# A linear-attention and ternary-FFN block: loads, squares and own norms of the prefix reordered, and a shorter last part of the output

**Trace summary.** The page is one execution under the profiler, slowest core; times in us unless marked ns, Lnnn a source line. Parts: engine busy times, 40 slices in busy tenths (PEclk is TensorE's granted clock), DMA queues, the critical chain, the costliest instruction groups (busy, mean ns, idle before and its releaser), DMA issues.

```text
span 425.1 us, 5207 instructions; the slowest of 8 cores (415.5 to 425.1 us)
## 1 busy us (share of the span) xinstructions
PE 398.6 (94%) x1891; PEld 304.5 (72%) x1891; DVE 262.1 (62%) x381; ACT 223.6 (53%) x387; POOL 87.7 (21%) x122
## 2 busy tenths in 40 slices
PE   8998799999997999959999399999899999999994
PEld 7886688888786888848788288888688864444454
DVE  3478873778785884937785545887732642333473
ACT  4594859886767777737655545443511442223300
POOL 1099713305325223123200100000000400000021
PEclk9999699999998999979999699999899999999998
DMA  8999253305573502151530260325000000000011
GB/s 197 303 264 292 81 150 99 101 0 139 159 212 111 221 1 100 49 213 42 191 148 1 80 219 0 103 96 197 2 0 2 0 2 2 1 0 2 0 51 49
DMA packets 12410, 41.24 MB, mean 97 GB/s; under 512 B 1376, under 2 KB 1632, under 8 KB 12256
## 3 DMA queue, kind: packets, MB, share of 16 engines
q1 hardware_dynamic: 12384, 40.90, 30.5%
HBM read 39.85 MB, written 1.05 MB: 96 GB/s over the span
## 4 chain that ended last, share of the span: by engine, by line
PE 54%; DMA 7%; DVE 7%; ACT 4%; issue 3%; SPq 1%; POOLq 0%; POOL 0%; ACTq 0%
PE work L491 21%; PE state L491 13%; PE state L733 13%; PE work L740 6%; DMA rows<-x_rows 4%; DVE codes L1146 2%; DMA stage_s<-w_ffn 2%; DVE below L1144 1%; DMA stage_c<-w_ffn 1%; PE state L740 1%; ACT t L847 1%; ACT magnitudes L906 1%; DVE x_odd L1107 1%; PE work L706 1%; DVE kv L1255 1%
## 5 line engine op out<-in xcount | busy, mean ns | idle before, releaser
L491 PE MATMUL state<-kv_parts 128*128 128x512 f32 x336 | 84.9, 398 | 1.4 <-DVE kv_parts L1063 1.4
L491 PEld LDWEIGHTS state<-kv_parts 128*128 128x128 f32 x336 | 63.9, 193 | 15.5 <-DVE kv_parts L1063 2.0
L1063 DVE TENSOR_TENSOR kv_parts<-t,kv_parts 128x512 fp32r<-128x512 f32 x56 | 49.3, 890 | 27.7 <-ACT kv_parts L854 24.1
L733 PE MATMUL state<-yT,codes 128*128 128x512 f16 (+1 forms) x352 | 57.4, 321 | 0.0
L733 PEld LDWEIGHTS state<-yT,codes 128*128 128x128 fp8e4 x352 | 29.2, 98 | 26.3
L1397 POOL TENSOR_SCALAR ln<-ln 128x1 f32<-128x1 f32 x8 | 3.0, 372 | 164.9 <-DVE ln L1274 85.0
L847 ACT ACTIVATE t<-t,rest 128x512 f32<-128x512 f32 x33 | 23.7, 719 | 24.3 <-DVE t L1122 24.3
L491 PE MATMUL work<-w_t,x_odd 128*128 128x512 f32 x144 | 36.4, 395 | 0.0
L491 PE MATMUL work<-w_kv,x_even 128*128 128x512 f32 x138 | 35.8, 410 | 0.2 <-ACT of_p_p L865 0.2
L491 PEld LDWEIGHTS work<-w_kv,x_even 128*128 128x128 f32 x138 | 27.4, 200 | 6.5 <-ACT of_p_p L865 0.7
L491 PEld LDWEIGHTS work<-w_t,x_odd 128*128 128x128 f32 x144 | 27.7, 193 | 6.0
(11 more groups left out here) (159 smaller groups left out, 676.3 us busy)
## 6 DMA issues: line engine op xcount, KB each, us to landing
rows<-x_rows SPq DMA_DIRECT2D x14, 512.0 KB, 6.0
x_raw<-x_pairs SPq DMA_DIRECT2D x12, 512.0 KB, 5.8
stage_r<-w_ffn SPq DMA_DIRECT2D x10, 512.0 KB, 7.3
stage_e<-w_ffn SPq DMA_DIRECT2D x8, 512.0 KB, 4.5
stage_s<-w_ffn SPq DMA_DIRECT2D x8, 512.0 KB, 3.8
stage_c<-w_ffn SPq DMA_DIRECT2D x8, 512.0 KB, 3.9
late<-w_late SPq DMA_DIRECT2D x6, 512.0 KB, 5.2
raw_vk<-w_vk SPq DMA_DIRECT2D x8, 256.0 KB, 7.8
```

The costliest lines, as they stand in the source:

```text
L491: mm = pe.matmul(dst, lhs(a), rhs(b), start=start and n == 0, stop=stop and n == 2, skip_group_check=True)
L733: mm = pe.matmul(dst[:, cols], codes[:, which * ET + t, k * P:(k + 1) * P], yT[:, part, k, cols], start=part == 0 and k == 0, stop=part == ...
L1063: dve.tensor_tensor(parts_of(use, 1), slot32(use)[:, 0:cols], parts_of(use, 0).bitcast(F32), ALU.subtract).then_inc(lo_ready, 1)
```

**Old kernel.**

| what | value |
|---|---|
| median of 3 runs | 428.12 us (425.41 to 428.43) |
| profiled execution, its own time | 426.94 us |
| its span, slowest core (core 5) | 425.1 us |
| spans of the other cores | 415.5 to 420.8 us |
| PE busy | 398.6 us (94%), 1891 matmuls |
| DVE, ACT, POOL busy | 262.1, 223.6, 87.7 us |
| mean granted TensorE clock, core 5 / median of the dies | 0.964 / 0.978 and 0.972 |

**Task.**

```python
xn = rms_norm(x)                                  # x: 4096 tokens x 512
q, k, v = silu(xn @ Wq.T), silu(xn @ Wk.T), silu(xn @ Wv.T)
g = sigmoid(xn @ Wg.T)
# causal linear attention, scanned over blocks of 64 tokens:
#   o_t = tril(q_t k_t^T) v_t + q_t kv ;  kv = kv + k_t^T v_t
attn = (o * g) @ Wp.T
x = layernorm(x + attn)
# ternary weights: scale = mean|W|, W_q = clip(round(W / scale), -1, 1) * scale
h = silu(x @ up_q.T) * (x @ gate_q.T)             # 2048 wide
out = layernorm(x + h @ down_q.T)
```

**Patch.** Rows of x are loaded three pairs ahead (two before), with the loads of rows 4 and 5 and of x 2 put into the start. ScalarE squares rows between the first quarter and the split of x in each pair. In the last pair the core's own rows are loaded and squared earlier, own x is split inside the pair, and the diagonals of the own norms are made ahead of the last codes. The sums of pieces are spread so that no pair has two pieces of the streaming slot. GpSimd makes the norms of pair 1 between the steps of the combined weights. DVE splits the state and the scores ahead of Wp. At the end the last tile is cut 384 + 128 columns instead of 256 + 256, the epsilon is added on DVE instead of GpSimd, and centring and scaling are one operation where DVE does them. The diff, uncut:

```diff
--- before.py
+++ after.py
@@ -43,7 +43,7 @@
 XO, WQ, WG, WP = 0, 2, 4, 6
 LATE = 8
 
-LAST_HALVES = [slice(0, D // 2), slice(D // 2, D)]
+LAST_PARTS = [slice(0, D - P), slice(D - P, D)]
 
 ROW_SCALE = 64.0
 H_SCALE = 8.0
@@ -134,8 +134,8 @@
          + [(8, 0), (9, 1), (10, 2), (11, 3), (14, 0), (15, 1), (12, 4), (13, 5), (8, 4), (9, 5)]
          + [(t, STREAM) for t in range(2 * PER_MAT + 1, PIECES)]
          + [(t, STREAM + 1 + t % 2) for t in range(2 * PER_MAT, PIECES)])
-SUMS = {0: [0, 1, 16], 1: [2, 3, 4], 2: [5, 6, 7], 3: [17], 4: [8, 9], 5: [10, 11], 6: [14, 15], 7: [12, 13], 8: [18, 19],
-        9: [20, 21], 10: [22], 11: [23]}
+SUMS = {0: [0, 1, 2, 16], 1: [3, 4, 17], 2: [5, 6, 7], 3: [18], 4: [8, 9], 5: [10, 11], 6: [14, 15, 19], 7: [12, 13], 8: [20],
+        9: [21], 10: [22], 11: [23]}
 CODES = {3: [0, 1], 4: [2, 3], 5: [4, 5], 6: [6, 7], 8: [12, 13], 9: [10, 11], 10: [14, 15], 11: [8, 9]}
 LATE_CODES = list(range(2 * PER_MAT, PIECES))
 SUM_ORDER = [t for q in range(PAIRS) for t in SUMS[q]]
@@ -443,23 +443,25 @@
         sp.wait_ge(firstlo_ready, KT)
         for n in range(RESIDENT, RESIDENT + 2):
             load_piece(n)
-        sp.wait_ge(wlo_ready, 2 * KT)
+        load_rows(4)
+        load_x(2)
+        load_rows(5)
+        sp.wait_ge(bank_full, len(EARLY))
+        load_piece(STREAM)
         sp.wait_ge(traw_ready, 4)
         for n in range(RESIDENT + 2, RESIDENT + 4):
             load_piece(n)
-        sp.wait_ge(bank_full, len(EARLY))
-        load_piece(STREAM)
         for q in range(PAIRS):
-            if q + 2 < PAIRS:
+            if 0 < q and q + 3 < PAIRS:
+                load_rows(q + 5)
+            if 0 < q and q + 2 < PAIRS:
                 load_x(q + 2)
-                load_rows(q + 4)
             if q == PAIRS - 2:
+                sp.wait_ge(xlo_ready, 2 * (PAIRS - 1))
+                sp.dma_start(rows_own[:], x_own_rows).then_inc(rows_own_loaded, 16)
                 sp.wait_ge(ssq_ready, PREFIX)
                 for n in range(2):
                     load_late(XO + n)
-            if q == PAIRS - 1:
-                sp.wait_ge(xlo_ready, 2 * (PAIRS - 1))
-                sp.dma_start(rows_own[:], x_own_rows).then_inc(rows_own_loaded, 16)
             for n in loads_at(q):
                 load_piece(n)
         for n in range(2):
@@ -478,7 +480,7 @@
         for tt in range(TT - 1):
             sp.wait_ge(out_ready, tt + 1)
             sp.dma_start(out[tt], y32[:, tt, :]).then_inc(out_stored, 16)
-        for done, half in zip(((out_ready, TT), (last_half_ready, 1)), LAST_HALVES):
+        for done, half in zip(((out_ready, TT), (last_half_ready, 1)), LAST_PARTS):
             sp.wait_ge(*done)
             sp.dma_start(out[TT - 1][:, half], y32[:, TT - 1, half]).then_inc(out_stored, 16)
         sp.wait_ge(out_stored, 16 * (TT + 1))
@@ -770,9 +772,9 @@
                 if tt == 0:
                     pe.wait_ge(hlo_ready, t + 1)
                 contract(t, work[tt][:], tt)
-        for dst, half in zip(LAST_BANKS, LAST_HALVES):
+        for dst, half in zip(LAST_BANKS, LAST_PARTS):
             for t in range(ET):
-                contract(t, dst[:, 0:D // 2], TT - 1, half)
+                contract(t, dst[:, 0:half.stop - half.start], TT - 1, half)
 
     @block.scalar
     def _(act):
@@ -787,7 +789,7 @@
             wait_late(act, n)
             ks = slice(2 * (n % 2), 2 * (n % 2) + 2)
             if n < WQ:
-                act.wait_ge(piece_coded, len(CODE_ORDER) - len(LATE_CODES))
+                act.wait_ge(piece_coded, max(coded(t) for t, slot in LOADS if slot < RESIDENT and last_load(t) == LOADS.index((t, slot))))
                 dst = x_own[:, 0, ks, :]
             elif n < WP:
                 act.wait_ge(product_done, product(PAIRS - 1, "P4"))
@@ -897,11 +899,13 @@
         def sum_piece(t):
             wait_piece(act, first_load(t))
             act.wait_ge(abs_done, summed(t) - 1)
+            if summed(t) == PIECES:
+                act.wait_ge(ssq_own_ready, TT)
             act.activation(magnitudes[:], slot_of_piece(LOADS[first_load(t)][1]), ACT.Abs, accum_out=asum[:, t:t + 1]).then_inc(abs_done, 1)
 
         def square_own(t):
             act.wait_ge(rows_own_loaded, 16)
-            act.wait_ge(abs_done, PIECES)
+            act.wait_ge(abs_done, PIECES - 1)
             act.wait_ge(ssq_own_ready, t)
             act.activation(magnitudes[:, 0:D], rows_own[:, t, :], ACT.Square, accum_out=ssq_own[:, t:t + 1]).then_inc(ssq_own_ready, 1)
 
@@ -917,9 +921,11 @@
         for use in SPLIT[:2]:
             function_of(use)
         square_x(0)
-        for use in SPLIT[2:2 * FIRST]:
+        for use in SPLIT[2:2 + FIRST]:
             function_of(use)
         square_x(1)
+        for use in SPLIT[2 + FIRST:2 * FIRST]:
+            function_of(use)
         function_of(PLAIN[0])
         function_of(PLAIN[1])
         sum_piece(SUMS[0][0])
@@ -939,33 +945,32 @@
                 high_of(q - 1, K_B)
             silu_of(q, K_A)
             high_of(q, K_A)
+            if q + 2 < PAIRS:
+                square_x(q + 2)
             if q + 1 < PAIRS:
                 split_x(q + 1)
+            else:
+                for t in range(TT // 2):
+                    square_own(t)
             keep(q, "P6", of_p6)
             if q + 1 < PAIRS:
                 split_combined(q + 1)
-            if q + 2 < PAIRS:
-                square_x(q + 2)
-            if q == PAIRS - 1:
-                for t in SUMS[q]:
-                    sum_piece(t)
+            else:
+                for t in range(TT // 2, TT):
+                    square_own(t)
+                act.wait_ge(ssq_own_ready, TT)
+                split_late(XO)
             keep(q, "P5", of_p1_p5)
-            if q < PAIRS - 1:
-                sum_piece(SUMS[q][0])
+            for t in SUMS[q][:1]:
+                sum_piece(t)
             silu_of(q, V_B)
             high_of(q, V_B)
+            for t in SUMS[q][1:]:
+                sum_piece(t)
             if q == PAIRS - 1:
-                for t in range(TT):
-                    square_own(t)
-                act.wait_ge(ssq_own_ready, TT)
-            else:
-                for t in SUMS[q][1:]:
-                    sum_piece(t)
+                split_late(XO + 1)
             silu_of(q, V_A)
             high_of(q, V_A)
-            if q == PAIRS - 1:
-                for n in range(2):
-                    split_late(XO + n)
         silu_of(PAIRS - 1, K_B)
         high_of(PAIRS - 1, K_B)
         split_late(WQ)
@@ -1019,8 +1024,8 @@
             act.activation(hT[:, 0, t, :], h32[:], ACT.Copy).then_inc(hhi_ready, 1)
 
 
-        last = y32[:, TT - 1, LAST_HALVES[1]]
-        act.wait_ge(centred, TT)
+        last = y32[:, TT - 1, LAST_PARTS[1]]
+        act.wait_ge(centred, 1)
         act.wait_ge(rstd2_ready, TT)
         act.activation(last, last, ACT.Copy, scale=rstd2[:, TT - 1:TT]).then_inc(last_half_ready, 1)
 
@@ -1202,18 +1207,20 @@
             add_up(q, V_B)
             if q + 1 < PAIRS:
                 low_combined(q + 1)
+            if q == PAIRS - 1:
+                dve.wait_ge(consts_ready, 4)
+                dve.wait_ge(rms_own_ready, 1)
+                dve.wait_ge(abs_done, PIECES)
+                for t in range(TT):
+                    dve.tensor_scalar(diagonals[:, t, :], ident[:], rms_own[:, t:t + 1], None, ALU.mult).then_inc(diagonal_ready, 1)
+                low_late(XO)
             for t in CODES.get(q, [])[1:]:
                 code_piece(t)
             low_part(quarters(q)[V_B])
             for m in SUMMED_IN:
                 if SUMMED_IN[m] == q:
                     sum_of_mat(m)
-        for n in range(2):
-            low_late(XO + n)
-        dve.wait_ge(consts_ready, 3)
-        dve.wait_ge(rms_own_ready, 1)
-        for t in range(TT):
-            dve.tensor_scalar(diagonals[:, t, :], ident[:], rms_own[:, t:t + 1], None, ALU.mult).then_inc(diagonal_ready, 1)
+        low_late(XO + 1)
         add_up(PAIRS - 1, K_B)
         low_part(quarters(PAIRS - 1)[V_A])
         low_part(quarters(PAIRS - 1)[K_B])
@@ -1246,15 +1253,14 @@
             scale_bank(("g", m))
             if m < KT - 1:
                 code_piece(LATE_CODES[m + 5])
-        ffn_scales()
-        for n in range(2):
-            low_late(WP + n)
-
         for t in range(KT):
             dve.wait_ge(kvhi_ready, t + 1)
             dve.tensor_tensor(kv[:, 1, t, :], state[t][:], kv[:, 0, t, :].bitcast(F32), ALU.subtract).then_inc(kvlo_ready, 1)
         for j in range(TT):
             low_part(("s", j))
+        for n in range(2):
+            low_late(WP + n)
+        ffn_scales()
         for m in range(KT):
             dve.wait_ge(o_done, m + 1)
             dve.wait_ge(function_done, len(BY_COLUMNS))
@@ -1315,17 +1321,20 @@
             dve.bn_aggr(ln2[:, tt, :], stats2[:, tt:tt + parts, :].rearrange("p n s -> p (n s)")).then_inc(mean2_ready, 1)
 
             dve.wait_ge(mean2_ready, tt + 1)
```

(63 more changed lines are left out.)

**Effect.** New time over old: 0.9457, so faster.

The changed kernel takes 404.89 us (median of 4 runs, 403.02 to 421.90), the kernel before 428.08 (425.41 to 428.43): a ratio of 0.9457, with a 95% interval of 0.9399 to 0.9514, so 5.4% or about 23 us less. The forecast was 407 us with a range of 400 to 416. On another chip, where both were timed again, the ratio was 0.9449 (0.9415 to 0.9483).

The account below looks back on a forecast made before the run. TensorE was taken to bound the kernel, busy 398.6 of 425.1 us; gains at its stops summed to 22 us, 428.1 - 22 = 406, taken as 407 because another core might then be slowest; range 400 to 416.

Parts of the forecast that it names:

- Bound by TensorE, sum over its stops: Whole kernel: TensorE busy 398.6 of 425.1 us, no matmul removed; ending its stops and slow stretches gains 22 us.
- Two streamed pieces in one pair: Pair 8: waits of 3.53 + 0.74 us, 2.2 slow, 0.61 in the next pair; one piece a pair gains 6.5 us.
- Norms of the first pair: Pair 1: 3.57 us idle, then 12 matmuls in 5.16 us; earlier GpSimd norms gain 5 us, about 1 given back.
- Rows a pair earlier: Late rows: 2.25 us wait plus about 1.8 slow behind a 9.17 us load; a pair of lead gains 3.5 us.
- Own norms inside the last pair: Own norms: 6.76 us wait, about 1.7 slow; some 2 us of wait left at first own product; gain 5 us.
- State ahead of Wp: Product against the state: can begin about 1 us before 302.52, as ScalarE ends the high parts at 300.6; gain 1 us.
- Tail: Kernel's end: GpSimd's 0.51 us goes and operations behind the last matmul are narrower; gain 0.9 us.
- The way to end slower: Ten pairs: earlier squares push ScalarE's P6 snapshot 1.2 us against 0.5 slack; 1.5 us stops, 431 us; slower given 0.02.

**Why the prediction was right, and where its terms were off.**

**The main cause.** The kernel is bound by TensorE, and four waits of it in and behind the prefix were removed: for the norms of the first pair, for rows of x that landed late, for two FFN pieces streamed through one slot within one pair, and for the norms of the core's own rows. Behind such a wait TensorE often also runs at a low clock for a while, twelve matmuls in up to 5.5 us instead of 2.9. With these four edits undone and the rest kept, the kernel took 0.9911 of the time before, with them 0.9449: they are 19.7 of the 23.5 us gained on that chip. After the change the 11 pairs run without one wait, 166.2 us instead of 178.9.

**Bound by TensorE, sum over its stops: right, and the close sum partly luck.** The matmuls are the same 1891, and the sum of 22 us (428.1 to 406, given as 407) met 404.9. The terms were less good than their sum: that of the first pair's norms was about 3 us too large for an average core and that of the streamed pieces about 2 us too small, and the edits outside of the four waits gave 3.8 us, where I had counted 1.9.

**Two streamed pieces in one pair: right in kind, 6.5 us was too small.** With the two sums of one pair bunched again and all else as changed, an average core took 8.7 us more (four cores read). ScalarE then stood up to 7.8 us until the second piece had landed, and TensorE up to 5.2 us for ScalarE. The kernel before already held more than I summed: 3.53 + 0.74 + 0.61 us of waits, and twelve matmuls 2.2 us over their 2.9, are 7.1 us; I rounded that down.

**Norms of the first pair: right in kind, 5 us is the worst core.** I took the 3.57 us of idle time and the slow twelve matmuls behind it from the slowest core. Between the two slowest cores the first product of pair 1 did begin 5.0 us sooner (55.55 to 50.56), but with GpSimd's old order put back alone, an average core of four took 1.8 us more (2.3 over six runs) and began that product 2.1 us later. Two things were smaller than I had them: the stop was 1.2 to 3.7 us by core, and the slow stretch of 2.2 us doesn't stand behind each stop. Behind a wait of 3.65 us twelve matmuls took 4.50 us and behind one of 2.53 us 4.40, but behind one of 3.02 us in another core 2.91. The 1 us that I had given back for the late combined weights was there, as a wait of 0.84 us.

**Rows a pair earlier: right, the size near its upper end.** With the old lead and the old place of ScalarE's squares put back, the waits of up to 2.3 us for ScalarE came back in three of four cores, and cost 3.4 us in the slowest one (forecast 3.5). Over five runs the slowest such core lost 2.4 us on average, and an average core 2.0.

**Own norms inside the last pair: right.** I expected 5 us and some 2 us of wait left at the first own product; 4.6 us were gained between the slowest cores, and the wait is 2.01 us in every core. VectorE's timeline shows why, in core 1 of the changed kernel:

```profile
214.00 0.87 DVE L1215 TENSOR_SCALAR diagonals<-ident,rms_own 128x128 f32<-128x128 f32 x4 [0.44 <-ACT magnitudes L904]
214.79 1.22 DVE L1047 TENSOR_TENSOR x_own<-late,x_own 128x1024 fp32r<-128x1024 f32 x1
...
216.71 1.29 DVE L1151 SCALAR_TENSOR_TENSOR codes<-stage_e,thr,below 128x1024 fp8e4<-128x1024 f32 x1
...
218.58 1.22 DVE L1047 TENSOR_TENSOR x_own<-late,x_own 128x1024 fp32r<-128x1024 f32 x1
```

Diagonals, the first low part, a code and a quarter (the low part of one of the pair's four results) stand ahead of the second low part, which TensorE waits for until 219.8 us. With the last pair as before and all else as changed, the wait of 6.8 us ahead of the own norms stood in all eight cores, and two cores read over three runs took 5.9 us more.

**State ahead of Wp: the step failed in the slowest core.** I took 1 us off the start of the product against the state. VectorE's new order does save about 0.9 us: with the old order the wait of TensorE is VectorE's wait for the last code pieces plus 0.85 to 1.10 us, with the new one it is that wait alone. But I took that load for fixed. Its landing kept VectorE waiting 0.2 to 2.6 us by core, and TensorE's wait was 2.56 us in the slowest core of the changed kernel, where it had been 2.08 in the slowest before; over the eight cores it fell only from 1.66 to 1.33 us. That the loads came later because the cores now reach this place together was only thought of, not tested.

**Tail: 0.9 forecast, 0.6 measured** (5.5 to 4.9 us behind the last matmul). All of it lies between that matmul and the issue of the last two stores (2.9 us before, 2.3 after); from there to the end it took 2.6 us in both.

**The way to end slower did not happen.** ScalarE squares rows ahead of the split of x, and I feared a wait of 1.5 us for its snapshot in each of ten pairs; there is not one such wait in the changed kernel.

**What to carry to other kernels.**

List the waits of the binding engine over all cores, not in one: in this kernel the waits that every core had in equal length came from the engines' order (6.8 us ahead of the diagonals, 2.0 ahead of the own k), and those that differed by core had a load in them (0 to 2.3 us for the rows, 3.5 to 4.4 for the streamed piece, 1.1 to 2.1 at the state). The stop ahead of the first pair's norms differed too (1.2 to 3.7 us), and why was not traced. Waits with a load in them count with their worst draw, as the slowest core is timed. Price a wait of TensorE of about 2 us or more as its length plus 0 to 2.6 us of low clock behind it, the second part as a chance, not a certainty. A stream through one slot should be asked for once in each stage, as the second piece can't be loaded before the first is used, and everything behind it on that engine stands (7.8 us of ScalarE here).

**What the runs showed of the hardware.**

Whether a low clock follows a stop of some 2 us is, as far as the runs show, a matter of chance, at equal length of the stop. Behind the same 2.01 us ahead of the own k, twelve matmuls took 4.4 to 4.6 us in three cores of the profiled execution of the changed kernel and 3.0 to 3.1 in five; when the same kernel was profiled on another chip, 4.3 to 4.6 us in seven cores and 3.1 in one; with only VectorE's order at the state undone, which changes nothing ahead of this stop, 4.5 to 4.6 us in all eight. In the first of these the granted clock was 0.66 in the five microseconds around the stop in one slow core, a mix of the two levels of 1.2 and 2.4 GHz, and 1.00 in one that was not slow. TensorE stood still in both; when it was kept busy with matmuls of ones instead, all eight cores took 3.00 us. The filling was profiled in one execution only.

The Trainium skill, on the page "TensorE: Matmul & The Clock Gate", in Part 1 on the clock gate, has the low clock as the default state, which activity releases, and says that its timing varies from run to run. By that rule, the runs agree: the filled stop kept the clock in eight of eight cores, and the unfilled one lost it in 18 of 24.
